# Matmuls whose result nobody reads, put into TensorE's waits of the last attention turns and of the second normalisation

## The chip, the cores and the metric

The program runs on the eight cores of one Trainium2 chip. Each core computes one sequence, and the cores exchange nothing. The time is the device time of the slowest core, in microseconds (us). The trace is of one profiled execution; all rows below are of it, and of core 4, the slowest, where nothing else is said.

## What is computed

One transformer layer with adaptive normalisation, for 8 sequences of 256 tokens with 256 features. Cut to what matters here:

```python
mod = (silu(c) @ wmod).reshape(8, 6, 1, 256)
sa, ca, ga, sb, cb, gb = (mod[:, i] for i in range(6))
h = layernorm(x) * (1 + ca) + sa
x = x + ga * attention(h)          # gated linear attention, 16 heads, 32 value heads
h = layernorm(x) * (1 + cb) + sb
x = x + gb * experts(h)            # 16 experts, the best 4 by a gate, and a shared one
```

ga and gb are first kept away from zero (at least 0.25 in size). `attention` ends with a projection W_out of the normalised and gated heads. In `experts` each token has h1 = h W1 and h3 = h W3 for every expert, then silu(h1) h3 times the expert's weight for the token, and W2 back to 256 features.

## The kernel before

The kernel has three blocks, one after the other: `start_phase` (modulation, first normalisation), `attention_phase` and `experts_phase`. At the end of a block each engine drains its own work and then meets the others (the instructions of this meeting have line L228); no engine begins the next block before.

**Attention.** The 16 heads are worked in 8 units of two. The program of each engine is written out by hand: a loop over turns i, in which each stage works on unit i, i - 1, i - 2 and so on, in an order that is fixed by the lines of the loop. The stages hand over through PSUM banks; a semaphore counts what fills a bank and one what empties it. In the last turns fewer and fewer stages are left. In turn i = 10 (`UNITS + 2`) TensorE finishes the last unit (7):

- `modulate` multiplies the rest of the modulation (L587), matmuls of one column.
- `turn_outputs` 0 and 1 (L553) turn the normalised outputs `On`. They need POOL's `On`, and the second one writes the same PSUM bank as the first, so it waits until VectorE has read that one (`gate_outputs`, L1058).
- `project_outputs` (L564) multiplies the gated outputs with W_out; of its eight matmuls two stand in turn 10 and six in turn 11. The trace has two records for each f32 matmul.

Then VectorE adds the attention's result to x (L1170, L1173), and the block ends.

**Experts.** VectorE begins with the second normalisation (`standardise`, L82 to L98), with a power of POOL (L77) in it. TensorE waits for its result, turns it (L1336), ScalarE makes `hT` of it with the modulation (L1398), TensorE computes the gate's logits (L1342, 16 columns each), ScalarE rounds `hT` into `hh` and VectorE takes the rest `hl` (L1483). TensorE's `up(s)` then multiplies tile after tile of the experts' W1 and W3 (L1303 to L1305, 12 records for a tile; the third tile is short, L1298) and `down(s)` brings the shared tiles back (L1329). ScalarE applies silu (L1381), VectorE multiplies the halves (L1459) and meanwhile finds the best four experts (L1486 to L1519). Behind tile 7 (`BACK`) TensorE turns the experts' weights, VectorE splits them in three (L1525, L213 to L216), and the routed tiles follow. Four PSUM banks (`UP_BANKS`) take the up projections in turn, so tile s waits for VectorE's half of tile s - 4. The weights of the later tiles are loaded from the block's start on (L1281).

Of the kernel before, what the change touches and what calls it, by code (L numbers as in the profile page):

```python
# [15 lines left out]
UNITS = HEADS // PER_UNIT  # L16
# [6 lines left out]
LEVELS = [2, 4, 8, 16, 32, 64]  # L23
# [197 lines left out]
def attention_phase(nc, k, ins):  # L221
# [6 lines left out]
    with ExitStack() as ctx:  # L228
# [42 lines left out]
        N = k.N  # L271
# [23 lines left out]
        ps = ctx.enter_context(nc.psum_tensor("ps", [P, 8, 512], fp32))  # L295
# [45 lines left out]
        def wait_free(eng, step, n):  # L341

            if count(step, n):
                eng.wait_ge(emptied[STEP[step][0]], count(step, n))
# [7 lines left out]
        def at(n, stage, *args):  # L352

            if 0 <= n < UNITS:
                stage(n, *args)
# [62 lines left out]
        def _(pe):  # L418
# [154 lines left out]
            def turn_decays():  # L573

                pe.wait_ge(act_step, 5)
                pe.wait_ge(dve_step, 9)
                for t in range(CHUNKS):
                    last = pe.transpose(tok[:, t, :], rows[:, t * P:(t + 1) * P], k.ident[0:3 * NV, 0:3 * NV])
                last.then_inc(rows_turned, 1)

            def modulate(i, h):

                if (i, h) == (0, 0):
                    pe.wait_ge(k.wmod_rest_in, 16)
                    wait_free(pe, "k", UNITS)
                m = 6 + i
                last = pe.matmul(mod2[:, i:i + 1], k.wmod_rest[:, h, (m - 4) * P:(m - 3) * P],  # L587
                                 k.scT[:, h:h + 1], start=(h == 0), stop=(h == KH - 1))
                if (i, h) == (3, KH - 1):
                    last.then_inc(mod2_ready, 1)  # L590

            def spread_gates(w, h):

                if (w, h) == (0, 0):
                    pe.wait_ge(k.wmod_rest_in, 16)
                    wait_free(pe, "dec0", UNITS)
                m = (4, 10)[w]
                last = pe.matmul(gate_rows[:, w, :], k.scT[:, h:h + 1].broadcast_to([P, P]),
                                 k.wmod_rest[:, h, (m - 4) * P:(m - 2) * P], start=(h == 0), stop=(h == KH - 1))
                if (w, h) == (1, KH - 1):  # L600
                    last.then_inc(gates_ready, 1)

            for i in TURNS:
                at(i - 3, read_state, "KS")
                at(i - 1, project, "q", 1)
                at(i - 2, level, 16, 0)
                at(i - 2, update, 8, 1)
                at(i - 1, turn, "Kt")
                at(i - 3, read_state, "QS")
                at(i - 2, level, 16, 1)  # L610
                at(i - 4, project_outputs, 0, 1)
                at(i - 3, solve, 0, 1)
                at(i - 2, update, 16, 0)
                at(i - 2, update, 16, 1)
                at(i - 4, project_outputs, 1, 0)
                at(i - 3, residual, 1, 1)
                at(i - 2, level, 32, 1)
                at(i - 1, project, "z0", 0)
                at(i - 1, project, "z0", 1)
                at(i - 1, turn, "Kback")  # L620
                at(i - 3, outputs, 0)
                at(i - 1, spread_decay, 1)
                at(i - 2, level, 32, 0)
                at(i - 3, solve, 1, 1)
                if i == UNITS + 2:
                    spread_gates(0, 0)
                at(i - 1, gram, 0)
                at(i - 2, update, 32, 1)
                at(i - 2, update, 32, 0)
                at(i - 3, residual, 2, 1)  # L630
                if i == UNITS + 2:
                    spread_gates(0, 1)
                at(i - 1, gram, 1)
                at(i - 2, level, 64, 1)
                at(i - 2, level, 64, 0)
                at(i - 1, project, "v0", 0)
                at(i - 1, project, "v0", 1)
                at(i - 3, solve, 2, 1)
                if i == UNITS + 2:
                    spread_gates(1, 0)  # L640
                at(i - 1, project, "z1", 0)
                at(i - 2, update, 64, 0)
                at(i - 2, update, 64, 1)
                at(i - 1, project, "z1", 1)
                at(i - 3, outputs, 1)
                if i == UNITS + 2:
                    spread_gates(1, 1)
                at(i - 1, start_inverse, 1)
                at(i - 2, solve, 0, 0)
                at(i - 1, start_inverse, 0)  # L650
                at(i - 1, project, "v1", 0)
                at(i - 1, project, "v1", 1)
                at(i - 1, level, 2, 1)
                at(i - 1, level, 2, 0)
                if i == UNITS + 1:
                    modulate(0, 0)
                at(i - 2, residual, 1, 0)
                at(i - 1, turn, "V0t")
                at(i - 1, update, 2, 1)
                at(i - 4, project_outputs, 1, 1)  # L660
                if i == UNITS + 2:
                    modulate(2, 1)
                    modulate(3, 0)
                    modulate(3, 1)
                at(i - 2, solve, 1, 0)
                at(i - 1, update, 2, 0)
                at(i, project, "k", 0)
                if i == UNITS + 1:
                    modulate(0, 1)
                at(i - 2, residual, 2, 0)  # L670
                at(i, project, "k", 1)
                at(i - 1, level, 4, 0)
                at(i - 3, turn_outputs, 0)
                at(i - 1, level, 4, 1)
                at(i - 1, turn, "V1t")
                if i == UNITS + 1:
                    modulate(1, 0)
                at(i - 2, solve, 2, 0)
                if i == UNITS + 1:
                    modulate(1, 1)  # L680
                at(i - 1, update, 4, 0)
                at(i - 3, turn_outputs, 1)
                if i == 0:
                    turn_decays()
                at(i, spread_decay, 0)
                at(i - 1, update, 4, 1)
                at(i - 3, project_outputs, 0, 0)
                at(i - 1, level, 8, 0)
                at(i - 2, state)
                if i == UNITS + 1:  # L690
                    modulate(2, 0)
                at(i, project, "q", 0)
                at(i - 1, level, 8, 1)
                at(i - 1, update, 8, 0)

        @block.scalar
        def _(act):
# [479 lines left out]
def experts_phase(nc, k, ins, out):  # L1177
# [11 lines left out]
    with ExitStack() as ctx:  # L1189
# [33 lines left out]
        ps = ctx.enter_context(nc.psum_tensor("ps_ffn", [P, 8, 512], fp32))  # L1223
# [62 lines left out]
        def _(pe):  # L1286
# [29 lines left out]
            def down(s):  # L1316
# [13 lines left out]
                                         start=False, stop=True, skip_group_check=True)  # L1330
                last.then_inc(tile_done, 1)

            pe.wait_ge(xn_done, 1)
            for f in range(KH):
                for j in range(CHUNKS):
                    last = pe.transpose(xn_turned[:, f, j * P:(j + 1) * P], norm.xn[:, j, f * P:(f + 1) * P],  # L1336
                                        k.ident[:])
            last.then_inc(turned, 1)
            pe.wait_ge(h_done, 1)
            for t in range(CHUNKS):  # L1340
                for h in range(KH):
# [202 lines left out]
def adaln_layer(nc, ins, out):  # L1544
    with ExitStack() as ctx:
# [46 lines left out]
        k.tail_loaded, k.wmod_rest_in = (ctx.enter_context(nc.semaphore(n)) for n in ("tail_loaded", "wmod_rest_in"))  # L1592
        start_phase(nc, k, ins)
        attention_phase(nc, k, ins)
        experts_phase(nc, k, ins, out)

# [82 lines left out]
```

## Time and profile before

| | |
|---|---|
| runs of the kernel, us | 408.95, 408.67, 408.77 (median 408.77) |
| the profiled execution's own time, us | 409.06 |
| its span, first to last instruction, on the slowest core, us | 407.2 (core 4) |
| spans of the eight cores, us | 404.6, 405.3, 406.9, 406.8, 407.2, 406.2, 406.8, 404.0 |
| mean granted clock of TensorE, by core | 0.975, 0.979, 0.949, 0.949, 0.954, 0.949, 0.954, 0.962 |
| TensorE busy with matmuls, core 4 | 349.9 us, 86% of the span |
| VectorE, ScalarE, POOL busy, core 4 | 297.5, 262.9, 211.4 us |

The time is longer than the span by what lies ahead of the first instruction and behind the last (here 1.9 us). The granted clock is the share of full speed that TensorE is given: 1.00 is 2.4 GHz, 0.50 is 1.2 GHz, and a mean between them is a stretch that has both. PE is TensorE, DVE VectorE, ACT ScalarE, POOL GpSimd, SP SyncE; PEld is TensorE's loading of weights. A matmul's length in a row contains its way through the array, so that two in a row overlap.

### The profile page before, as it was taken

The numbers are of one execution on the slowest core, as the hardware profiler recorded it, in microseconds if no ns is written. First come the engines' busy times: TensorE is split into PE (matmuls) and PEld (weight loads), VectorE is DVE, ScalarE is ACT, GpSimd is POOL, SyncE is SP. The second block draws the span as 40 slices with busy tenths as digits, with TensorE's granted clock in tenths as the row PEclk, the third lists the DMA queues.
The fourth block names the chain that finished last, engine by engine and source line by source line (L and its number), as shares of the span: only waits on it lengthen the run. The fifth ranks groups of instructions, "written<-read, shape, count | busy, mean of one in ns | idle before, by whom it ended". The sixth has DMA issues, their size and how long they took to land. (4 is left out here: it accounts for less than half of the span.)

```text
span 407.2 us, 9098 instructions; the slowest of 8 cores (404.0 to 407.2 us)
## 1 busy us (share of the span) xinstructions
PE 349.9 (86%) x3342; PEld 319.4 (78%) x3342; DVE 297.5 (73%) x633; ACT 262.9 (65%) x700; POOL 211.4 (52%) x188
## 2 busy tenths in 40 slices
PE   2525878999999999999999999999889629989996
PEld 2415776888998999999999999998767518979895
DVE  4466786997997997988889789695342366676865
ACT  2443475788877877888788788786715126475554
POOL 0312483654773774684574575461222243579854
PEclk9976997999999999999999999999999686999999
DMA  7460040050050060051033028006310049500000
GB/s 196 137 205 0 2 155 4 2 158 2 3 159 2 2 191 20 2 151 60 2 105 107 2 60 214 20 19 172 122 54 0 2 115 312 194 0 2 0 2 26
DMA packets 8395, 30.31 MB, mean 74 GB/s; under 512 B 1888, under 2 KB 2624, under 8 KB 7200
## 3 DMA queue, kind: packets, MB, share of 16 engines
q1 hardware_dynamic: 8064, 29.22, 24.6%
q8 instruction: 27, 0.44, 0.5%
q10 hardware_dynamic: 288, 0.52, 0.4%
q14 instruction: 16, 0.13, 0.1%
HBM read 29.47 MB, written 0.26 MB: 73 GB/s over the span
## 5 line engine op out<-in xcount | busy, mean ns | idle before, releaser
L891 POOL TENSOR_TENSOR Wl<-W,Wh 128x512 fp32r<-128x512 f32 x47 | 61.4, 1314 | 27.2 <-ACT Wh L710 27.2
L427 PE MATMUL ps<-hh,Wh 128*128 128x256 f32 x192 | 63.2, 329 | 8.8 <-DVE E L975 4.3
L899 POOL TENSOR_TENSOR U<-Araw,ident 128x512 f16<-128x512 f32 (+1 forms) x32 | 40.7, 1283 | 36.1 <-DVE Araw L994 36.1
L429 PE MATMUL ps<-hh,Wl 128*128 128x256 f32 x192 | 56.4, 294 | 0.0
L428 PE MATMUL ps<-hl,Wh 128*128 128x256 f32 x192 | 56.4, 294 | 0.0
L765 ACT ACTIVATE XZ<-ps 128x512 f16<-128x512 f32 x80 | 47.4, 601 | 7.3 <-PE ps L498 7.3
L427 PEld LDWEIGHTS ps<-hh,Wh 128*128 128x128 f32 x192 | 38.7, 201 | 11.6 <-issue 11.3
L953 DVE SCALAR_TENSOR_TENSOR rawv<-ps,W,rawv 128x255 f32<-128x255 f32 (+2 forms) x96 | 41.6, 475 | 0.9
L773 ACT ACTIVATE Y<-ps 128x512 f32<-128x512 f32 x48 | 28.8, 600 | 20.2 <-PE ps L516 16.3
L1017 DVE TENSOR_TENSOR N<-ps,mlev 128x256 f16<-128x256 f32 x96 | 38.4, 416 | 3.0 <-PE ps L485 2.8
L428 PEld LDWEIGHTS ps<-hl,Wh 128*128 128x128 f32 x192 | 39.0, 203 | 0.3
L429 PEld LDWEIGHTS ps<-hh,Wl 128*128 128x128 f32 x192 | 38.8, 202 | 0.0
L913 POOL TENSOR_TENSOR oscale<-omean,half 128x4 f32<-128x4 f32 x16 | 17.3, 1079 | 40.7 <-ACT omean L805 40.7
L473 PE MATMUL ps<-Y,U 128*128 128x128 f32 x256 | 35.3, 281 | 2.6 <-issue 2.6
L564 PE MATMUL ps<-WO,gated 128*128 128x256 f32 x128 | 36.0, 410 | 0.0
L975 DVE TENSOR_TENSOR_SCAN E<-ps,diagb 128x512 f32<-128x512 f32 x16 | 19.5, 1220 | 21.6 <-PE ps L454 20.1
L473 PEld LDWEIGHTS ps<-Y,U 128*128 128x128 f32 x256 | 31.6, 191 | 3.9 <-issue 3.4
L710 ACT ACTIVATE Wh<-W 128x512 fp32r<-128x512 f32 x47 | 28.8, 631 | 1.0 <-PEq L116 1.0
L1303 PE MATMUL ps_ffn<-hh,Fh 128*128 128x256 f32 x96 | 28.9, 301 | 0.0
L1304 PE MATMUL ps_ffn<-hl,Fh 128*128 128x256 f32 x96 | 27.9, 291 | 0.0
L1305 PE MATMUL ps_ffn<-hh,Fl 128*128 128x256 f32 x96 | 27.8, 290 | 0.0
L498 PE MATMUL ps<-XZ,N 128*128 128x64 f16 x384 | 25.8, 194 | 0.0
(222 smaller groups left out, 1013.8 us busy)
## 6 DMA issues: line engine op xcount, KB each, us to landing
W<-in_wh SPq DMA_DIRECT2D x8, 1552.0 KB, 9.1
F_rest<-in_fw SPq DMA_DIRECT2D x16, 384.0 KB, 11.6
WO<-in_wo SPq DMA_DIRECT2D x8, 512.0 KB, 3.9
W<-in_fw SPq DMA_DIRECT2D x8, 384.0 KB, 8.6
late<-in_wmod_rest SPq DMA_DIRECT2D x1, 1024.0 KB, 6.3
esel<-in_esel SPq DMA_DIRECT2D x1, 528.0 KB, 12.2
wmod<-in_wmod SPq DMA_DIRECT2D x1, 512.0 KB, 6.2
x<-in_x ACTq DMA_DIRECT2D x1, 256.0 KB, 3.0
```

The costliest lines, as they stand in the source:

```text
L427: pe.matmul(out, Wh[s][:, b, h, :], k.hh[:, h, :], start=(h == 0), stop=False)
L428: pe.matmul(out, Wh[s][:, b, h, :], k.hl[:, h, :], start=False, stop=False)
L429: last = pe.matmul(out, Wl[s][:, b, h, :], k.hh[:, h, :], start=False, stop=(h == KH - 1))
L473: last = pe.matmul(bank(step)[:, q * P:(q + 1) * P], left(q), right(q), start=True, stop=True)
L564: last = pe.matmul(yacc[:, c, :], gated[:, v, j * P:(j + 1) * P], of(WO, n)[:, b, v, :], start=False, stop=True, skip_group_check=True)
L710: act.activation(Wh[s][:], projection_weights(n, step), ACT.Copy).then_inc(high_done[s], 1)
L765: ins = act.activation(both, bank(step).rearrange("p (w j b) -> p w j b", w=2, b=b), ACT.Copy)
L891: pool.tensor_tensor(Wl[s][:], projection_weights(n, step), Wh[s][:].bitcast(fp32), ALU.subtract) \
L899: pool.tensor_tensor(out[:, 4 * c:4 * c + 4, :], Araw[:, c].rearrange("p b v t -> p (b v) t"), k.ident[:].unsqueeze(1).broadcast_to([P, 4, ...
L953: last = dve.scalar_tensor_tensor(out[:, b, back:T], src[:, b, 0:T - back], of(W, n)[:, b, tap:tap + 1], out[:, b, back:T], ALU.mult, ALU.add)
L1017: empties(dve.tensor_tensor(half(N[b][:], b, g, 0), columns(bank(step)[:, 0:256], b), mask, ALU.mult), step)
L1303: pe.matmul(up_bank(s, w), high, hh[:, h, :], start=(h == 0), stop=False)
```

## The change

A helper `keep_busy(times)` is added to both blocks. It issues so many matmuls of a 128 x 128 identity (fp16) with 512 columns of `N[64]`, an fp16 buffer of the attention. They write a PSUM bank that is free at that time (`Xt0`'s bank in the attention, bank 3 in the experts, which the first `up` overwrites later). Nothing reads the result, and the matmuls wait for no semaphore and set none. They stand in TensorE's program at five places: 12, 4 and 8 in the last turns and behind them, 18 and 4 in the second normalisation.

```diff
+            def keep_busy(times):
+                for _ in range(times):
+                    pe.matmul(bank("Xt0"), k.ident16[:], N[LEVELS[-1]][:, 0:4, :].rearrange("p q n -> p (q n)"),
+                              start=True, stop=True)
...
                     modulate(3, 0)
                     modulate(3, 1)
+                    keep_busy(12)
...
                 if i == UNITS + 1:
                     modulate(1, 1)
+                if i == UNITS + 2:
+                    keep_busy(4)
                 at(i - 1, update, 4, 0)
                 at(i - 3, turn_outputs, 1)
...
                 at(i - 1, level, 8, 1)
                 at(i - 1, update, 8, 0)
+            keep_busy(8)
...
+            def keep_busy(times):
+                for _ in range(times):
+                    pe.matmul(ps[:, 3, :], k.ident16[:], k.N[LEVELS[-1]][:, 0:4, :].rearrange("p q n -> p (q n)"),
+                              start=True, stop=True)
+
+            keep_busy(18)
             pe.wait_ge(xn_done, 1)
...
             last.then_inc(turned, 1)
+            keep_busy(4)
             pe.wait_ge(h_done, 1)
```

TensorE's program at the end of the attention, as the difference of the two (+ is the changed kernel, where L606 is the matmul of `keep_busy`):

```order
 L564 MATMUL ps<-WO,gated 128x256 x2
 L587 MATMUL ps<-scT,late 128x1 x3
-L553 MATMUL ps<-ident,On 128x128 x8
+L606 MATMUL ps<-N,ident 128x512 x12
+L553 MATMUL ps<-ident,On 128x128 x4
+L606 MATMUL ps<-N,ident 128x512 x4
+L553 MATMUL ps<-ident,On 128x128 x4
 L564 MATMUL ps<-WO,gated 128x256 x8
+L606 MATMUL ps<-N,ident 128x512 x8
```

The two groups of transposes (L553) stood side by side; now 12 matmuls stand ahead of them, 4 between them, and 8 between the output projection (L564) and the end of the block.

TensorE's program at the start of the experts, in the changed kernel (L1346 is `keep_busy` there, L1353 the transposes that were L1336, L1360 the logits that were L1342; the branches lead from the attention block into this one):

```order
L228 UNCONDITIONAL_BRANCH
L1295 UNCONDITIONAL_BRANCH
L1346 MATMUL ps_ffn<-N,ident 128x512 x18
L1353 MATMUL ps_ffn<-ident,ln_xn 128x128 x4
L1346 MATMUL ps_ffn<-N,ident 128x512 x4
L1360 MATMUL ps_ffn<-gate,hT 128x16 x4
```

Before, the transposes and the logits stood there next to each other, at the block's start. The other engines' programs and the transfers are as they were.

## Rows read from the trace of the kernel before

**Rows 1.** The page: its span, and the granted clock in 40 slices.

```profile
span 407.2 us, 9098 instructions; the slowest of 8 cores (404.0 to 407.2 us)
...
PEclk9976997999999999999999999999999686999999
```

**Rows 2.** Spans and mean granted clock by core.

```profile
core 2: 406.9 us, clock 0.949
```

**Rows 3.** Core 4 in stretches of 1 us; columns as in the first row.

```profile
core 4: us, PE busy (x) PEld busy (x) DVE busy (x) ACT busy (x) POOL busy (x), PEclk, DMA share, GB/s
...
318.00:319.00 1.00, 0.00 (x0) 0.02 (x1) 0.05 (x1) 0.00 (x0) 0.91 (x1) 0.74 0.00 0
...
325.00:326.00 1.00, 1.00 (x6) 0.84 (x5) 0.00 (x0) 0.00 (x0) 0.00 (x0) 0.85 0.00 0
...
332.00:333.00 1.00, 0.00 (x0) 0.00 (x0) 1.00 (x1) 0.00 (x0) 1.00 (x2) 0.56 1.00 294
...
342.00:343.00 1.00, 1.00 (x9) 1.00 (x9) 0.85 (x2) 0.26 (x1) 0.66 (x1) 0.82 0.93 335
```

**Rows 4.** TensorE's timeline, core 4, last turns: start, length, work, [idle before].

```profile
299.52 0.63 PE L553 MATMUL ps<-ident,On 128*128 128x128 f32 x4 [0.18 <-DVE gated L1058]
...
304.70 1.03 PE L564 MATMUL ps<-WO,gated 128*128 128x256 f32 x4
...
319.01 1.09 PE L553 MATMUL ps<-ident,On 128*128 128x128 f32 x4 [2.82 <-issue]
321.03 1.08 PE L553 MATMUL ps<-ident,On 128*128 128x128 f32 x4 [0.94 <-DVE gated L1058]
321.91 5.29 PE L564 MATMUL ps<-WO,gated 128*128 128x256 f32 x16
```

**Rows 5.** The end of the attention block (L228), core 4.

```profile
L228 PEldq DRAIN  x1: 4163/4163/4163, 323.1 to 323.1; - x1
...
L228 DVEq DRAIN  x1: 24/24/24, 328.9 to 328.9; - x1
```

**Rows 6.** TensorE's timeline, core 4, second normalisation and first up projections.

```profile
334.45 1.11 PE L1336 MATMUL ps_ffn<-ident,ln_xn 128*128 128x128 f32 x4 [7.25 <-DVE ln_xn L98]
336.68 1.89 PE L1342 MATMUL ps_ffn<-gate,hT 128*128 128x16 f32 x8 [1.11 <-ACT hT L1398]
338.41 0.56 PE L1303 MATMUL ps_ffn<-hh,Fh 128*128 128x256 f32 x1
...
342.39 0.28 PE L1303 MATMUL ps_ffn<-hh,Fh 128*128 128x256 f32 x1
...
343.10 1.89 PE L1298 MATMUL ps_ffn<-hT,Ft 128*96 128x256 f32 x8
```

**Rows 7.** VectorE's timeline, core 4, normalisation and routing.

```profile
329.21 0.76 DVE L82 BATCH_NORM_STATS2 ln_stats<-x 128x6 f32<-128x256 f32 x2 [0.55 <-PEq L228]
...
337.32 0.69 DVE L1483 TENSOR_TENSOR hl<-hT,hh 128x512 fp32r<-128x512 f32 x1 [2.15 <-ACT hh L1402]
...
341.84 0.42 DVE L1459 TENSOR_TENSOR half<-silu,ps_ffn 128x256 f32<-128x256 f32 x1 [0.65 <-ACT silu L1381]
...
349.67 0.42 DVE L1459 TENSOR_TENSOR half<-silu,ps_ffn 128x256 f32<-128x256 f32 x1
...
355.19 0.42 DVE L1459 TENSOR_TENSOR half<-silu,ps_ffn 128x256 f32<-128x256 f32 x1 [1.01 <-ACT silu L1381]
```

**Rows 8.** The nearest rows to a 16-bit matmul of 512 columns, core 4.

```profile
56.48 0.39 PE L454 MATMUL ps<-dsplit,dsel 96*128 96x256 bf16 x2 [0.44 <-ACT V L735]
...
363.11 0.28 PE L1313 MATMUL ps_ffn<-csplit,esel 96*128 96x256 bf16 x1 [0.75 <-DVE inner L1476]
```

**Rows 9.** TensorE's timeline of core 2, the output projection.

```profile
322.13 4.94 PE L564 MATMUL ps<-WO,gated 128*128 128x256 f32 x16
```

**Rows 10.** TensorE in turn 1, core 4: timeline row.

```profile
58.35 0.36 PE L427 MATMUL ps<-hh,Wh 128*128 128x256 f32 x1 [1.01 <-DVE E L975]
```

**Rows 11.** The same stretch by windows of 1 us (columns: rows 3).

```profile
59.00:60.00 1.00, 1.00 (x16) 0.91 (x14) 1.00 (x4) 0.00 (x0) 0.97 (x1) 0.53 0.96 397
```


## What the change is expected to do

> **What bounds the kernel now.** I read the page first, then the spans of the cores, then stretches of 1 us, and last the timelines of TensorE and VectorE over the places that the change touches. The page's clock row shows 9 in the whole middle of the span and two dips: at the start, which the change does not reach, and in slices 32 to 34, about 315 to 346 us [rows 1]. There the last turns of the attention, the residual, the second normalisation and the first expert tiles run one after the other, and little overlaps.
>
> The stretches of 1 us date the clock changes on core 4, the slowest. A mean of 0.74 over 318:319 is 0.48 us at 2.4 GHz and the rest at 1.2 GHz, so the clock fell at 318.48. In the same way it rose at 325.30, fell at 332.12 and rose at 342.36 [rows 3]. So from 318.5 to 325.3 and from 332.1 to 342.4 TensorE works at 1.2 GHz. Ahead of the first fall it had been idle since the last `modulate` (the idle before L553 is 2.82 us) [rows 4]; ahead of the second it had been idle since the output projection ended at 327.20. Ahead of each rise it had worked without a pause, on the output projection from 321.91 [rows 4] and on the up projections from 338.41 [rows 6].
>
> Where does that lie on the path that sets the end? In the last turns the path is POOL's `On`, the transposes (L553), VectorE's gating, more transposes, and then 16 records of the output projection (L564) in a row: TensorE is the bound from 321.91 to 327.20. After the block it is VectorE's chain up to the transposes (L1336), then ScalarE's hT, and from 338.41 TensorE again: VectorE's halves wait for ScalarE's silu, which waits for TensorE, as the row at 355.19 with 1.01 us of idle shows [rows 7]. The work after that (the split of the combine weights, then the routed tiles) starts from there, so what TensorE gains by 355 moves the end by as much.
>
> **The change, part by part.** It removes nothing and adds no wait. It adds 46 matmuls in five groups: 12 ahead of the first transposes of the outputs, 4 ahead of the second, 8 behind the output projection, 18 ahead of the transposes of the normalisation, 4 ahead of the logits.
>
> *Price of one.* The trace has no 16-bit matmul of 512 columns. Two bf16 matmuls of 256 columns end 0.39 us after the start, one alone 0.28 [rows 8], so another 256 columns cost 0.11 us at 2.4 GHz, and 512 cost 0.22. The upper end at that clock is an f32 record of L564: four take 1.03 us, their tail included, 0.26 each at most [rows 4]. At 1.2 GHz the price is twice that, 0.44. I take 0.22, from the rows with the same kind of operand.
>
> *Do they fit in the idle time?* 12 x 0.22 = 2.64 us in 2.82 us of idle: yes. 4 x 0.22 = 0.88 us in the 0.94 us that TensorE waits for the gating: yes, just. 18 x 0.22 = 3.96 us between the block's start (329.21) and the transposes (334.45), 5.24 us: yes, with 1.28 to spare. 4 x 0.22 = 0.88 us in the 1.11 us of waiting for hT: yes [rows 4, 6, 7]. If that cover were gone, each would cost its whole length.
>
> *The 8 at the block's end do not quite fit.* TensorE's drain there begins at 323.1 and lasts 4.16 us, to 327.26, and VectorE's begins at 328.9 [rows 5], so TensorE has about 1.65 us before it becomes the last at the block's end. 8 x 0.22 = 1.76. I charge 0.1 us, with 0 and 0.4 (8 x 0.26 - 1.65) as ends.
>
> *What a clock that holds gives back, on core 4.* I take it that TensorE, now fed nearly all the time from 316 on, stays at 2.4 GHz through both dips.
> 1. First transposes: 1.09 us at 1.2 GHz, 0.63 at 2.4 GHz [rows 4]: 0.46 saved. The gating and its wait move along with them.
> 2. Second transposes: the output projection starts 0.88 us after them (321.91 - 321.03) and would at twice the clock start 0.44 after: 0.44 saved.
> 3. Output projection: 325.30 - 321.91 = 3.39 us of it ran at half clock; the same work takes 1.69: 1.69 saved.
> 4. The block's end: 0.1 lost.
> 5. Transposes of the normalisation: 1.11 against 0.63: 0.48 saved.
> 6. From hT to the first up matmul. The logits (L1342) take from 336.68 to 338.57 at 1.2 GHz, and the up projections follow them at 338.41, overlapped. At full clock the logits take about half of 1.89 us, and then the last thing awaited is VectorE's `hl`, which ends at 338.01 [rows 7]; with 0.04 to start, 0.36 saved.
> 7. Up projections of tiles 0 and 1: 24 records from 338.41 to 343.10. The last six, at full clock, take 343.10 - 342.39 = 0.71, or 0.118 each [rows 6]; 24 would take 2.83 instead of 4.69: 1.86 saved.
>
> Sum: 0.46 + 0.44 + 1.69 - 0.10 + 0.48 + 0.36 + 1.86 = 5.19 us.
>
> *Is anything late next?* VectorE's routing runs beside the up projections. Its first half waits 0.65 us for silu at 341.84; it moves with the normalisation (2.49 + 0.48 = 2.97 us) and loses that wait, so it comes 3.6 us earlier. The half at 349.67, on which tile 7 waits for its bank, then ends near 346.5, while TensorE wants to begin tile 7 near 348.0: it ends now a little before the half at 355.19, at 354.7 as an estimate, less 12 x 0.118 = 1.42 us for the tile, less 5.19. So 1.5 us stay in hand, and the gain is not lost there.
>
> *Other cores.* The end is that of the slowest. Core 2 ends at 406.9 [rows 2], and its output projection takes 4.94 us where core 4's takes 5.29 [rows 9, 4], so it has 0.35 us less to gain; with some 0.1 less in step 7 (an estimate) it gains 4.7 and ends at 402.2. Core 4 ends at 407.2 - 5.2 = 402.0. The slowest ends near 402.2, 5.0 us earlier than now. Against the profiled execution's own 409.06 us that is 404.1; the runs shown lie 0.3 below it (median 408.77), which would give 403.8. I predict **404.0 us**.
>
> **The rivals.**
>
> *A: the clock falls again in the second normalisation.* Short idle times have not kept it up everywhere: at 59.06 on core 4 it fell (mean 0.53 over 59:60) although the longest idle just before was 1.01 us and TensorE worked in between [rows 10, 11]. The changed kernel has such a place: behind the 18 matmuls come 1.28 us of idle, four transposes, the 4 matmuls, some idle again and the logits with their 16 columns, and only then the up projections. If the clock falls there, step 7 is lost (1.86 us) and at most steps 5 and 6 with it; the time is then 404.0 + 1.9 = 405.9, or 406.7 with the 0.84 us of those steps gone. For it speaks the row at 59; against it, that the 4 matmuls stand in the middle of the gap. The Trainium skill (TensorE: Matmul & The Clock Gate, Part 4: PE-mode transpose) says that transposes do not count as busy work for the clock in the way that other matmuls do. By that rule the gap holds only the 4 matmuls and the logits, and A is what happens; no row here separates the two. Chance 0.27.
>
> *B: the added matmuls do not hold the clock, and the kernel is slower.* If the clock falls at 318.5 all the same, the second group runs at 0.44 each: 1.76 us in 0.94, 0.8 late. The 8 behind the projection cost 0.1. The 18 begin at full clock and change to half, about 5 us for 5.24, and the 4 ahead of the logits take 1.76 in 1.11, 0.65 late. All dips stay, and the sum is +1.5 us: 410.3 on the median. It is decided by whether the clock in 318:319 is still halved. Against it speaks that the clock rose, both times, while TensorE worked without a pause [rows 3]. Chance 0.05.
>
> *C: only part of it.* The 8 matmuls or the start of the 18 hold up more than I charge (0.26 each, fetching of instructions, a late barrier), or only the second dip goes on the slowest core (0.48 + 0.36 + 1.86 = 2.7 us): 406.1 to 408. Chance 0.06.
>
> **How the numbers follow.** The forecast, a clock that holds through both dips on all cores, has 0.62; its own range is 403.2 to 404.9 (up to 0.4 at the block's end, 0.5 for the spread of the cores). A covers 405.4 to 406.7. The range 403.2 to 406.6 holds both but for a little. About 0.2% (0.8 us) is what a measurement of this kernel can tell from no change. The forecast, A and nearly all of C are faster by more than that: 0.93. Same: 0.02, from the end of C. Slower: 0.05, from B.
>
> **What would show each step right or wrong.** The profile of the changed kernel should show a clock of 1.00 in every stretch of 1 us from 300 to 400. L553 should take 0.63 twice and L564's 16 records about 3.6 us. TensorE's drain should end within 0.2 us of VectorE's. The 18 matmuls should be done 1 us before the transposes of the normalisation start, which should take 0.63; the first up matmul should come 1.4 us after hT. The first 24 up records should take 2.9 us. I am wrong if the clock is 0.50 around the first up projections (A), if it is 0.50 in the output projection (B), or if the routing makes TensorE wait ahead of tiles 5 to 7.

## The result, and the profile after

The changed kernel takes **404.39 us** (median of four runs, 404.22 to 404.44), the kernel before 408.72 us on the same chip (408.56 to 408.95). The ratio is 0.9893, with a 95% interval of 0.9876 to 0.9910: 4.3 us faster, where the forecast was 4.8 (408.77 to 404.0). The time lies inside the range (403.2 to 406.6) and inside the forecast's own (403.2 to 404.9). The profiled execution took 404.22 us. One execution each of two kernels below, `thirty_ahead` (442.4 us) and `early_turns` (441.04 us), ran in a slower state of the chip, with mean granted clocks down to 0.84 and 0.83; they are left out of the ratios, intervals and ranges, and move the medians given by 0.05 us at most.

The page of the profile, core 2, which is now the slowest; it answers to [rows 1]:

```profile
span 402.3 us, 9190 instructions; the slowest of 8 cores (399.5 to 402.3 us)
...
PEclk9965798999999999999999999999999999999999
```

Spans and mean clocks of the two cores that the prediction followed ([rows 2] for core 2; core 4 had 407.2 us):

```profile
core 2: 402.3 us, clock 0.970
...
core 4: 402.0 us, clock 0.970
```

The digits 6, 8 and 6 of slices 32 to 34 are gone; the dip at the start is still there. In stretches on core 4 (columns of [rows 3]), the first two answer to the falls in [rows 3], and the last takes 325 us at once:

```profile
318.00:319.00 1.00, 0.80 (x7) 0.57 (x6) 0.00 (x0) 0.00 (x0) 0.35 (x1) 1.00 0.00 0
...
332.00:333.00 1.00, 0.89 (x5) 0.20 (x2) 0.08 (x1) 0.94 (x2) 1.00 (x2) 1.00 0.92 209
...
75.00:400.00 325.00, 309.05 (x3042) 279.82 (x3040) 247.36 (x521) 226.56 (x623) 182.22 (x160) 1.00 0.23 71
```

The clock column (the third from the end) is 1.00 in each. A mean over 325 us could hide a short fall, but in stretches of 1 us, too, it is 1.00 on all eight cores from 70 to 397 us: TensorE is granted 2.4 GHz through both places of the change. Only on cores 1, 5 and 6, which end early, does it fall once more, in the last 2 us of their spans.

TensorE's timeline of core 4 over the places of the change answers to [rows 4] and [rows 6]. L606 and L1346 are the added matmuls, L553 the transposes of the outputs, L564 the output projection, L1353 the transposes of the normalisation, L1360 the logits, L1313 the first record of the up projections and L1308 the short tile behind 24 of them.

```profile
315.50 2.75 PE L606 MATMUL ps<-N,ident 128*128 128x512 f16 x12
318.45 0.63 PE L553 MATMUL ps<-ident,On 128*128 128x128 f32 x4 [0.20 <-issue]
318.92 1.03 PE L606 MATMUL ps<-N,ident 128*128 128x512 f16 x4
320.01 0.63 PE L553 MATMUL ps<-ident,On 128*128 128x128 f32 x4
320.48 3.62 PE L564 MATMUL ps<-WO,gated 128*128 128x256 f32 x16
323.94 1.89 PE L606 MATMUL ps<-N,ident 128*128 128x512 f16 x8
326.13 4.04 PE L1346 MATMUL ps_ffn<-N,ident 128*128 128x512 f16 x18 [0.30 <-PEq L228]
331.37 0.66 PE L1353 MATMUL ps_ffn<-ident,ln_xn 128*128 128x128 f32 x4 [1.19 <-DVE ln_xn L98]
331.86 1.03 PE L1346 MATMUL ps_ffn<-N,ident 128*128 128x512 f16 x4
333.13 1.07 PE L1360 MATMUL ps_ffn<-gate,hT 128*128 128x16 f32 x8 [0.25 <-ACT hT L1416]
334.57 0.36 PE L1313 MATMUL ps_ffn<-hh,Fh 128*128 128x256 f32 x1 [0.37 <-issue]
...
337.52 1.89 PE L1308 MATMUL ps_ffn<-hT,Ft 128*96 128x256 f32 x8
```

The added matmuls fill TensorE's waits and make none of the groups here late: the idle ahead of the first L553 is 0.20 us where it was 2.82, and 1.19 us are left ahead of L1353. All the kernel's own groups there run at full speed.

The end of the attention block (L228) on core 4, for [rows 5]:

```profile
L228 PEldq DRAIN  x1: 4050/4050/4050, 321.8 to 321.8; - x1
...
L228 DVEq DRAIN  x1: 24/24/24, 325.8 to 325.8; - x1
```

TensorE's drain ends at 321.8 + 4.05 = 325.85 and VectorE's begins at 325.8: a tie. VectorE's timeline on core 4, for [rows 7] (`hl`, then the halves of tiles 0, 1, 3 and 7):

```profile
326.13 0.75 DVE L82 BATCH_NORM_STATS2 ln_stats<-x 128x6 f32<-128x256 f32 x2 [0.58 <-PEq L228]
333.78 0.69 DVE L1501 TENSOR_TENSOR hl<-hT,hh 128x512 fp32r<-128x512 f32 x1 [1.70 <-ACT hh L1420]
337.67 0.42 DVE L1477 TENSOR_TENSOR half<-silu,ps_ffn 128x256 f32<-128x256 f32 x1
341.10 0.42 DVE L1477 TENSOR_TENSOR half<-silu,ps_ffn 128x256 f32<-128x256 f32 x1
...
344.62 0.42 DVE L1477 TENSOR_TENSOR half<-silu,ps_ffn 128x256 f32<-128x256 f32 x1
...
349.81 0.42 DVE L1477 TENSOR_TENSOR half<-silu,ps_ffn 128x256 f32<-128x256 f32 x1 [1.01 <-ACT silu L1399]
```

The first half no longer waits for silu (0.65 us before): VectorE is now the later of the two there. The last row shows that by tile 7 the half waits 1.01 us for silu again, as before, so that TensorE sets the pace.

### The profile page after: what moved, and what is told of

Its sections match the earlier page's. It is cut to its first block and busy times, and to the rows that moved or that the text cites. A ratio compares the mean times of both kernels' runs of the same rounds, so it can differ in the third digit from the quotient of the medians.

```text
span 402.3 us, 9190 instructions; the slowest of 8 cores (399.5 to 402.3 us)
## 1 busy us (share of the span) xinstructions
PE 354.3 (88%) x3388; PEld 318.2 (79%) x3388; DVE 297.5 (74%) x633; ACT 263.0 (65%) x700; POOL 211.6 (53%) x188
## 5 line engine op out<-in xcount | busy, mean ns | idle before, releaser
L427 PE MATMUL ps<-hh,Wh 128*128 128x256 f32 x192 | 63.0, 328 | 8.8 <-DVE E L985 4.3
L427 PEld LDWEIGHTS ps<-hh,Wh 128*128 128x128 f32 x192 | 38.4, 200 | 11.7 <-issue 11.5
L564 PE MATMUL ps<-WO,gated 128*128 128x256 f32 x128 | 34.3, 394 | 0.0
L1313 PE MATMUL ps_ffn<-hh,Fh 128*128 128x256 f32 x96 | 28.0, 292 | 0.4 <-issue 0.4
```

Source lines behind the costliest of these rows:

```text
L427: pe.matmul(out, Wh[s][:, b, h, :], k.hh[:, h, :], start=(h == 0), stop=False)
L1313: pe.matmul(up_bank(s, w), high, hh[:, h, :], start=(h == 0), stop=False)
```

## The experiments

None of these kernels leaves out work of the layer; they differ only in which unread matmuls or transposes they issue. The times, each with the kernel before in the same comparison:

| kernel | us | before, us | ratio, 95% interval |
|---|---|---|---|
| the change itself | 404.39 | 408.72 | 0.9893, 0.9876 to 0.9910 |
| attention_only | 406.91 | 408.83 | 0.9951, 0.9937 to 0.9965 |
| norm_only | 406.63 | 408.83 | 0.9943, 0.9928 to 0.9959 |
| sixteen_columns | 408.66 | 408.83 | 0.9999, 0.9991 to 1.0007 |
| without_four | 405.49 | 408.83 | 0.9919, 0.9907 to 0.9931 |
| sixteen_at_end | 406.13 | 408.88 | 0.9931, 0.9914 to 0.9947 |
| thirty_ahead | 405.41 | 408.88 | 0.9913, 0.9896 to 0.9929 |
| early_turns | 399.88 | 408.88 | 0.9778, 0.9764 to 0.9793 |
| early_all | 399.55 | 408.88 | 0.9772, 0.9757 to 0.9786 |
| transposes_for_four | 404.20 | 408.35 | 0.9899, 0.9882 to 0.9915 |
| none_at_end | 404.11 | 408.35 | 0.9893, 0.9879 to 0.9908 |

**Each dip alone.** `attention_only` keeps the groups of 12, 4 and 8:

```diff
-            keep_busy(18)
             pe.wait_ge(xn_done, 1)
...
-            keep_busy(4)
             pe.wait_ge(h_done, 1)
```

> The three groups of the last turns (12, 4, 8) stay, the two of the second normalisation (18, 4) are gone. Theory (the whole gain is TensorE's clock, held in each dip by the matmuls that stand there): the first dip is gone and the second is as before. Steps 1 to 4 of the sum are left, 0.46 + 0.44 + 1.69 - 0.1 = 2.5 us: 406.2 us, with a clock of 1.00 in the output projection and of 0.50 in the first up projections. Rival (one dip brings the other: once the clock holds through the first it also holds through the normalisation): 404.4. Rival (the gain comes from the normalisation alone): 408.7.

`norm_only` keeps the groups of 18 and 4:

```diff
-                    keep_busy(12)
...
-                if i == UNITS + 2:
-                    keep_busy(4)
...
-            keep_busy(8)
```

> The two groups of the second normalisation (18, 4) stay, the three of the last turns are gone. Theory (each dip by itself): the first dip stays, the clock is back at 1.00 when the experts' block begins, and the 18 and the 4 hold it there. Steps 5 to 7 are left, 0.48 + 0.36 + 1.86 = 2.7 us: 406.0 us. Rival (without the 8 behind the output projection the clock falls before the 18 can hold it): the 18 then take up to 7.7 us at half clock for 5.2 us of waiting, and the kernel comes to 408.7 or above.

The first took 1.92 us less than the kernel before, the second 2.20 us less. Together that is 4.1, beside 4.3 for the whole change: the matmuls at each place remove the dip at that place, and the two gains add. The clock of `attention_only`, core 1, in stretches of 1 us:

```profile
328.00:329.00 1.00, 0.00 (x0) 0.00 (x0) 0.46 (x1) 0.14 (x1) 1.00 (x2) 0.66 0.83 252
...
338.00:339.00 1.00, 1.00 (x8) 1.00 (x7) 0.41 (x1) 0.90 (x2) 0.00 (x0) 0.72 0.89 286
```

and of `norm_only`, core 0:

```profile
318.00:319.00 1.00, 0.12 (x1) 0.15 (x2) 0.00 (x0) 0.00 (x0) 0.78 (x1) 0.73 0.00 0
...
325.00:326.00 1.00, 1.00 (x5) 0.83 (x5) 0.00 (x0) 0.00 (x0) 0.00 (x0) 0.85 0.00 0
332.00:333.00 1.00, 1.00 (x6) 0.34 (x4) 1.00 (x2) 0.00 (x0) 1.00 (x2) 1.00 1.03 293
```

The first kernel has only the second dip, from 328.3 to 338.6; the second only the first, in the same two stretches as before [rows 3]. Both times are 0.6 to 0.7 us above what was expected: the expectations add up core 4's steps, which come to 5.2 us for both dips, while the whole change gained 4.3.

**Is it the matmuls' work, or that TensorE has something to issue?** `sixteen_columns` issues the same 46 matmuls at the same places with 16 columns instead of 512:

```diff
-                    pe.matmul(bank("Xt0"), k.ident16[:], N[LEVELS[-1]][:, 0:4, :].rearrange("p q n -> p (q n)"),
+                    pe.matmul(bank("Xt0")[:, 0:16], k.ident16[:], N[LEVELS[-1]][:, 0, 0:16],
...
-                    pe.matmul(ps[:, 3, :], k.ident16[:], k.N[LEVELS[-1]][:, 0:4, :].rearrange("p q n -> p (q n)"),
+                    pe.matmul(ps[:, 3, 0:16], k.ident16[:], k.N[LEVELS[-1]][:, 0, 0:16],
```

> All five groups stay with as many matmuls, but each has 16 columns in place of 512, so the instructions are there and the array has little to do. Theory (it is the array's work that keeps the clock): both dips come back as in the kernel before, 408.7 us, and the granted clock is 0.50 in the output projection and in the first up projections. Rival (it is enough that TensorE's queue is never empty, by whatever it holds): 404.4 us.

The ratio is 0.9999, and the clock falls twice as before, here on core 2 in the same two stretches of 1 us:

```profile
318.00:319.00 1.00, 0.00 (x0) 0.00 (x0) 0.35 (x3) 0.00 (x0) 0.83 (x2) 0.72 0.00 0
...
332.00:333.00 1.00, 0.00 (x0) 0.00 (x0) 1.00 (x1) 0.00 (x0) 1.00 (x1) 0.55 0.92 318
```

Place and number of the instructions are the same, so the gain hangs on the length of the matmuls in the waits and not on there being instructions. It also shows that 46 more instructions by themselves cost nothing that can be measured.

**Rival A, made to happen.** `without_four` leaves out only the four matmuls between the transposes of the normalisation and the logits:

```diff
             last.then_inc(turned, 1)
-            keep_busy(4)
             pe.wait_ge(h_done, 1)
```

> Only the 4 matmuls between the transposes of the normalisation and the logits are taken out. Theory (the transposes and the logits alone do not hold the clock): on the cores where the fall lands in this place the first up projections run at 1.2 GHz for some 3 us, and the slowest core loses 1.5 to 1.9 us: 405.9 to 406.3 us. Rival (the 18 alone are enough): 404.4 us, and the clock is 1.00 on all cores from 300 us on.

It takes 1.1 us more than the change (405.30 to 405.52 against 404.22 to 404.44), or 1.0 if each is set against the kernel before in its own comparison (3.34 us gained against 4.33). On the slowest core, 6:

```profile
334.00:335.00 1.00, 0.75 (x7) 0.65 (x6) 0.68 (x1) 0.98 (x2) 0.22 (x1) 0.86 1.23 246
335.00:336.00 1.00, 0.88 (x4) 0.91 (x5) 0.18 (x2) 0.97 (x3) 0.00 (x0) 0.50 0.77 206
...
338.00:339.00 1.00, 1.00 (x10) 1.00 (x9) 0.60 (x2) 0.90 (x2) 0.00 (x0) 0.93 1.11 273
```

The clock falls at 334.72 and is back at 338.14; the other seven cores show the same fall between 332.4 and 335, each within 0.7 us of its first up matmul. The matmuls ahead of it are the same as in the change, up to the four that are missing. So rival A's place was the right one: without these 0.9 us of work the clock falls around the start of the up projections. The loss is below the 1.9 us put on rival A, since only 3.0 us of the up projections run at half clock here (335.12 to 338.14, against 338.41 to 342.36 in the kernel before): the first 24 records take 4.27 us on this core, 1.3 more than in the change.

**Do transposes hold the clock?** `transposes_for_four` puts eight unread transposes of the f32 identity in the place of the four matmuls:

```diff
-            keep_busy(4)
+            for _ in range(8):
+                pe.transpose(ps[:, 3, 0:P], k.ident[:], k.ident[:])
             pe.wait_ge(h_done, 1)
```

> In place of the 4 matmuls between the transposes of the normalisation and the logits stand 8 transposes of the identity (f32, 128 columns) whose result nobody reads; 8 x 0.11 = 0.87 us, as long as the 4. Theory (transposes count as work for the clock like other matmuls): the clock holds on all cores, 404.4 us. Rival (they do not count, the rule by which the fall in the normalisation was likely): the clock falls as in the kernel without the 4, 405.5 us.

TensorE's timeline of its core 0 (L1357 are the eight):

```profile
332.26 1.04 PE L1357 MATMUL ps_ffn<-ident 128*128 128x128 f32 x8
333.53 1.06 PE L1361 MATMUL ps_ffn<-gate,hT 128*128 128x16 f32 x8 [0.24 <-ACT hT L1417]
334.97 0.36 PE L1313 MATMUL ps_ffn<-hh,Fh 128*128 128x256 f32 x1 [0.37 <-issue]
```

They fill the wait as the four matmuls do (1.04 us against 1.03), and the up projections behind them run at full speed; the clock is 1.00 on all eight cores from 70 to 396 us. The time is 404.20 us, where the kernel with nothing in this place took 405.49. Against the kernel before in the same comparison that is 4.15 us gained, beside 3.34 with nothing there; as the two intervals of the ratio overlap, the clock shows the difference more surely than the time does. The Trainium skill (TensorE: Matmul & The Clock Gate, Part 4: PE-mode transpose) says that transposes do not count as busy work for the clock in the way that other matmuls do; by that this kernel would have been like `without_four`. Here the measurement differs from the page: eight transposes of 128 columns held the clock as four matmuls of 512 columns did. No run here tries transposes alone in a longer gap.

**The matmuls at the block's end.** `sixteen_at_end` doubles them, `none_at_end` leaves them out:

```diff
-            keep_busy(8)
+            keep_busy(16)
```

> The 8 matmuls behind the output projection become 16; the rest is the changed kernel. Theory (TensorE's drain and VectorE's end together now, within 0.1 us, so each further matmul holds up the block's end by its whole length): 8 x 0.216 = 1.7 us more, 406.1 us. Rival (the engines do not wait for matmuls that nobody reads): 404.4 us.

```diff
-            keep_busy(8)
```

> The 8 matmuls behind the output projection are taken out; the rest is the changed kernel. Theory (TensorE has worked without a pause just before, and the 18 come 2 us later, so the clock holds without the 8, and they hold up the block's end by no more than 0.1 us): 404.3 to 404.4 us. Rival (they are needed): the clock falls behind the block's start on some cores, the 18 run in part at half clock, and the kernel comes to 405 to 407 us.

Eight more cost 1.7 us (406.13 us), and the block's end on core 2 of `sixteen_at_end` shows why:

```profile
L228 PEldq DRAIN  x1: 4050/4050/4050, 324.1 to 324.1; - x1
...
L228 DVEq DRAIN  x1: 24/24/24, 326.4 to 326.4; - x1
```

TensorE's drain now ends at 328.15, 1.7 us behind VectorE's, and all engines wait for it: a result that nobody reads is waited for at the end of a block all the same. Without any of the eight the time is 404.11 us, the ratio that of the change. They are not needed for the time. In this one profile, though, the clock of two cores (2 and 5) fell behind the block's end; in the profile of the change it did so on no core. On core 5, the slowest:

```profile
327.00:328.00 1.00, 1.00 (x5) 0.40 (x3) 0.64 (x6) 1.00 (x3) 0.18 (x1) 0.57 0.18 18
...
330.00:331.00 1.00, 1.00 (x5) 0.47 (x4) 1.00 (x1) 0.00 (x0) 1.00 (x2) 0.73 1.24 261
```

There the 18 take 5.73 us instead of 4.04. They have 1.19 us to spare, so that most of the dip lies in the waiting time: the transposes start 0.33 us later behind the block's start than in the change (5.57 us against 5.24), and the clock is back ahead of the up projections.

**The 18.** `thirty_ahead` makes them 30:

```diff
-            keep_busy(18)
+            keep_busy(30)
```

> The 18 matmuls ahead of the transposes of the normalisation become 30. Theory (there are 1.2 us of idle behind the 18, and what goes beyond that is on the path): 12 x 0.216 = 2.6 us, less 1.2, is 1.4 us more, 405.8 us. Rival (another chain than the normalisation binds there, so that TensorE has more room): 404.4 us.

It took 405.41 us, 1.0 more than the change. On its core 0 the thirty take 6.64 us from the block's start and the transposes follow without idle, 6.47 us after the start where the change has 5.24: 1.2 us late, a little less than expected.

**The first dip of the span.** `early_turns` adds 48 more of the same matmuls in the waits of turns 0 to 2, with the number of each set by the idle times in the profile of the change:

```diff
+                if i == 2:
+                    keep_busy(3, "Y0_0")
                 at(i - 2, level, 32, 1)
+                if i == 1:
+                    keep_busy(9, "Y0_0")
                 at(i - 1, project, "z0", 0)
...
                 if i == 0:
+                    keep_busy(16, "Y0_0")
                     turn_decays()
+                    keep_busy(6, "Y0_0")
                 at(i, spread_decay, 0)
...
+                if i in (0, 1):
+                    keep_busy((10, 4)[i], "Y0_0")
                 at(i, project, "q", 0)
```

> Four groups more, in TensorE's waits of the first turns: 16 ahead of the transposes of the decays, 6 ahead of the first spread of the decays, 10 and 4 ahead of the first q projections of units 0 and 1, 9 ahead of the first z0 projection, 3 in turn 2. Theory (the dips of the first 70 us cost the slow cores as the late ones did): with the clock up from about 24 us on, the projections between 31 and 44 us, some 10 us of work at half clock, take about half, of which TensorE is the bound in about 4 us, and the fall at 65 us with its 1.5 us is gone; the slowest core gains 3 to 5 us, 400 to 401 us. Rival (the first group is issued at half clock, 16 x 0.43 = 6.9 us in a wait of 4.2, and gives back the gain): 403 to 405. Rival (VectorE and POOL bind there): 404.4 less the 1.5 us at 65.

It takes 399.88 us, 4.5 less than the change, and beats both kernels. The page of its profile, core 6:

```profile
span 398.0 us, 9286 instructions; the slowest of 8 cores (397.0 to 398.0 us)
...
PEclk9999999999999999999999999999999999999999
```

The row says 9 for the first 20 us as well, but the matmuls there have the lengths of half speed (four of L570 take 1.94 us at 16.91; 1.05 is the full-speed length, as `early_all` shows below), so the clock column cannot be relied on before its first change in these traces. Where the 4.5 us come from is read at the same matmuls of both kernels. TensorE's timeline of `early_turns`, core 6:

```profile
43.15 0.36 PE L427 MATMUL ps<-hh,Wh 128*128 128x256 f32 x1 [0.36 <-DVE PT L1020]
...
314.62 0.63 PE L553 MATMUL ps<-ident,On 128*128 128x128 f32 x4 [0.20 <-issue]
```

and of the change, core 2:

```profile
46.21 0.36 PE L427 MATMUL ps<-hh,Wh 128*128 128x256 f32 x1 [0.60 <-DVE PT L1012]
...
318.80 0.63 PE L553 MATMUL ps<-ident,On 128*128 128x128 f32 x4 [0.20 <-issue]
```

At 32 us `early_turns` is not ahead yet (the L427 that starts at 31.97 there starts at 31.72 in the change); at the change's 46 us it is 3.06 us ahead: the dip from 24 to 44 us is worth that. A shorter one in the change, from 64 to 69 us, adds most of the rest: at the last turn's transposes the lead is 4.18 us, and at the end of the span 4.3.

`early_all` goes further back, into the block ahead of the attention. A spare buffer of ones feeds four matmuls ahead of the first normalisation's transposes and six behind them, besides those of `early_turns`:

```diff
+            dve.memset(spare[:], 1.0).then_inc(spare_set, 1)
...
+            keep_busy(4)
             pe.wait_ge(ident_in, 16)
             pe.wait_ge(xn_done, 1)
...
             last.then_inc(turned, 1)
+            keep_busy(6)
```

> The same as early_turns, and 4 and 6 matmuls on a buffer of ones in the first block, ahead of and behind the transposes of the first normalisation. Theory (TensorE is then at work without a long pause from 7 us on, and the clock is up when the attention begins, so that the 16 take 3.5 us and fit): 1 to 2 us below early_turns, 398.5 to 400 us. Rival (the first clock rise comes no sooner): the same as early_turns.

This expectation failed: 399.55 us (399.06 to 399.85) cannot be told from `early_turns` (399.35 to 400.07). On core 2 the first projections do run faster, but the work behind them hardly comes sooner:

```profile
17.52 1.05 PE L581 MATMUL ps<-hT,wab 128*64 128x256 f32 x4 [0.30 <-PEq L116]
...
25.43 0.36 PE L589 MATMUL ps<-ident,O 96*128 96x96 f32 x2 [1.78 <-DVE O L1139]
```

L581 takes 1.05 us instead of 1.94 (the same matmuls are L570 elsewhere). But the first block's end is held up by the six, which run to 17.22: from the first matmul (8.53) to L581 it is 8.99 us, where `early_turns` has 8.48 (core 6, 8.43 to 16.91). And the next step, which turns VectorE's `O`, waits 1.78 us for VectorE. A faster TensorE gains nothing where VectorE's chain is the later one.

## Why the prediction was right, and where it missed

**The clock.** The mechanism was the forecast's: the clock holds through both dips on all cores, and the kernel's own matmuls there run at 2.4 GHz. With 16 columns in place of 512 both the clock and the gain are gone (`sixteen_columns`), and each half of the change removes its own dip and brings its part of the gain.

**The price and the fit.** 0.22 us for a matmul was right: 18 take 4.04 us and four take 1.03, both with the tail of the last, so that 14 more cost 3.01, 0.215 each. Estimated from a pair of bf16 matmuls of half the width [rows 8], it held. All groups fitted where the prediction put them, the 18 with 1.19 us to spare (predicted 1.28).

**Step by step on core 4**, from the starts and lengths of the rows above and of [rows 4 to 7]:

| step | predicted, us | measured, us |
|---|---|---|
| 1 first transposes | 0.46 | 0.46 (2.02 to 1.56 from the first L553 to the second) |
| 2 second transposes | 0.44 | 0.41 (0.88 to 0.47 until L564) |
| 3 output projection | 1.69 | 1.67 (5.29 to 3.62) |
| 4 block's end | -0.10 | -0.02 (2.01 to 2.03 from the end of L564 to L82) |
| 5 and 6 transposes to first up matmul | 0.84 | 0.76 (3.96 to 3.20) |
| 7 first 24 up records | 1.86 | 1.74 (4.69 to 2.95) |
| sum | 5.19 | 5.02 |

The largest error is in step 7. The price of 0.118 us came from the last six of the 24 records. In the changed kernel the first of the 24 takes 0.19 us until the second starts, and the others 0.120 each. In step 6 the first up matmul starts 0.10 us after `hl` ends, not 0.04.

**The step that missed: "is anything late next?"** The prediction looked at one place, tile 7's bank, and found 1.5 us in hand. There it was right: the half of tile 3 ends at 345.04, and tile 7, which needs its bank, begins at 347.76. But it overlooked that VectorE's half is awaited by `down` as well, and this comes much earlier. TensorE's rows of `down` for tiles 0, 1 and 2, with the loading of the half as weights (PEld) for tile 1 (core 4, before):

```profile
344.82 1.03 PE L1329 MATMUL ps_ffn<-W,half 128*128 128x256 f32 x4
...
347.00 0.74 PEld L1329 LDWEIGHTS ps_ffn<-W,half 128*128 128x128 f32 x4
347.12 1.03 PE L1329 MATMUL ps_ffn<-W,half 128*128 128x256 f32 x4
...
349.41 1.03 PE L1329 MATMUL ps_ffn<-F2t,half 96*128 96x256 f32 x4
```

and after, the same core:

```profile
339.24 1.03 PE L1339 MATMUL ps_ffn<-W,half 128*128 128x256 f32 x4
...
341.63 0.73 PEld L1339 LDWEIGHTS ps_ffn<-W,half 128*128 128x128 f32 x4
341.63 1.13 PE L1339 MATMUL ps_ffn<-W,half 128*128 128x256 f32 x4
...
344.03 1.03 PE L1339 MATMUL ps_ffn<-F2t,half 96*128 96x256 f32 x4
```

Two tiles stood 2.30 and 2.29 us apart, and now 2.39 and 2.40. The half of tile 1 ends at 341.52 (341.10 + 0.42), behind the routing's work on VectorE, and TensorE can load it only then, at 341.63. Before, the loading began 0.12 us ahead of the first matmul of `down`, beside the work in front; now it begins with it. So that matmul starts 0.1 us late and the group of four takes 0.1 us more. From L1308 (L1298 before) to the half of tile 7 the time went from 12.09 to 12.29 us: 0.2 us of the gain went back to a wait that was not there before. It was TensorE's gain of 5.6 us by L1308 (343.10 to 337.52) against VectorE's 4.2 at its first half (341.84 to 337.67) that used up the slack. The price was small; what failed is that the prediction named the wait that would not come and missed the one that came.

**The sum against the time.** The predicted end of core 4, 402.0 us, is met to the tenth, but partly by luck. The modulations ahead of the change end 0.56 us earlier in this execution (315.63, against 319.01 - 2.82 = 316.19); none of the added matmuls has run by then, and core 4's clock had four dips in the first 70 us of the one profile and two in the other. 0.56 + 5.02, less 0.2 for the routing and 0.2 between the half of tile 7 and the end, whose cause stays open, is the 5.2 us measured. Without that luck core 4 gains 4.6 us and not the 5.2 of the sum, which is where most of the difference between the gain forecast (4.8) and measured (4.3) lies. The slowest core, 2, ends at 402.3 where 402.2 was forecast, and was lucky as well: its modulations end 0.42 us earlier than before, without which it gains 4.2 us and not 4.7. The rest of the way to 404.39 is how the runs lie around the profiled one: their median is 0.2 above it, where 0.1 below had been taken.

**The rivals.** A did not happen, but `without_four` shows how near it was: with 0.9 us of work less in the gap the clock falls there on all eight cores. Its chance leaned in part on the rule on transposes of the Trainium skill (TensorE: Matmul & The Clock Gate, Part 4: PE-mode transpose), which `transposes_for_four` contradicts in this place. B is excluded by the clock in every stretch, and with it the slower end. C's first part was tried from the other side: the margins at the block's end and ahead of the transposes are used up to within 0.1 and 1.2 us, and the matmuls beyond them cost about their length. Its second part, one dip alone, is what `norm_only` measured: 2.2 us, where 2.7 had been worked out.

## What to carry to other kernels

Where a clock row shows TensorE at half speed behind a wait, first see whether it is the bound in the slow stretch; if it is, unread matmuls in the wait can give that time back, as they did here, as long as their summed length stays below the idle that the timeline shows, the drain at a block's end included. Look for every such stretch: the dips of the first 70 us, which the change left alone, were worth as much (4.5 us) as the two that it took away (4.3 us). And for each engine that is now reached sooner, list all who wait for its results and not only the last: here it was the earlier wait that had no slack left.

## What was not expected of the hardware

- Eight unread transposes of 128 f32 columns held the granted clock as well as four 16-bit matmuls of 512 columns (404.20 and 404.39 us; 405.49 with neither, where it fell on all eight cores).
- Matmuls of 16 columns in the same waits did not hold it (408.66 us against 408.83 before), though TensorE had as many instructions at the same places.
- Most of the spread of the cores goes with the early dips: with the first turns filled, the eight cores end within 1.0 us of each other (397.0 to 398.0), against 2.8 us with the change alone (399.5 to 402.3).
